# Row scales spread by TensorE, attention pulled forward, and all down units' row maxima between the gate/up steps

## The chip, the cores and the metric

One Trainium2 chip, all 8 cores, each with one batch entry of 256 tokens and its own copy of all weights to load. The time is in device microseconds, of the slowest core, as the median of several runs.

## What is computed

Gated cross attention by autocorrelation, then a gated feed-forward layer whose activations and weights are rounded to 8-bit integers with one scale per row.

```python
# x: (8, 256, 1024), ctx: (8, 256, 1024); Wg, Wu: (2752, 1024), Wd: (1024, 2752)
def autocorrelation(Q, K, V):                      # 8 heads of 128, over axis L = 256
    corr = ifft(fft(q) * conj(fft(k))).real
    w, idx = top_k(corr, 11); w = softmax(w)       # per channel
    out = sum_i w_i * v[min(idx_i + pos, L - 1)]

def ffn(h):
    x = rmsnorm(h) * rmsnorm_weight
    q, s = quant_act(x)                            # round(x / s), s = max|x| / 127 per token
    Wgq, wsg = quant_w(Wg); Wuq, wsu = quant_w(Wu) # s = max|W| / 127 per row
    gate = (q @ Wgq.T) * s * wsg.T;  up = (q @ Wuq.T) * s * wsu.T
    h = silu(gate) * up
    q2, s2 = quant_act(h); Wdq, wsd = quant_w(Wd)
    return (q2 @ Wdq.T) * s2 * wsd.T

x = x + tanh(g_x) * autocorrelation(layernorm(x), ctx, ctx)
x = x + tanh(g_f) * ffn(layernorm(x))
```

## The kernel before

Each engine has its own instruction stream, written out by hand in one `Block`, and the streams meet only in semaphores. What an engine does next is fixed by its own order; an instruction that waits holds everything behind it on that engine.

**The weights** come in 30 units. Units 0 to 21 (`NI` = 22) are 128 rows of the gate and the up matrix (1024 KB; unit 21 is half that), units 22 to 29 (`NK` = 8) are 128 rows of the down matrix (1376 KB). Every unit takes the same way: SyncE loads it into a part of `raw` (`load`, L460), VectorE takes the largest value of each row and from it scale and inverse (`weights` of the vector stream, L817: L803, L809, L815), GpSimd multiplies by the inverse and rounds (L541, L545), TensorE transposes 128x128 blocks of it into one of `T_SLOTS` = 4 PSUM slots (L1111, L1118), ScalarE copies each slot to `wT` or the down tiles (`empty_slot`, L623). A gate/up unit has two slots' worth of blocks, a down unit three. In `raw` lie `GU_SLOTS` = 4 gate/up units, unit u in place u % 4; the down units have places that overlap these, and one more place, in the room of `U` (`raw_range`, L409). Before a load, SyncE waits in `load` until TensorE has transposed the last unit that held any of the place (`raw_before`, L416): unit u + 4 waits for unit u; 23 for 19, 24 and 25 for 21, 26 for 22, 27 for 23, 28 for 24, 29 for 25. SyncE issues the loads in the order 0 to 20, 22, 21, 23 to 29.

**The stages.** First attention, in two halves of the heads, with the first units between its parts on every engine. TensorE does spectra, correlations, `weight_transposes`, `weight_spectra` and four `aggregate` groups; VectorE picks the largest correlations (`largest`, `keep`). Then the token rows are normalised and rounded (`normalised`, `token_scales`) and `queries(t)` transposes the tokens. `Q_AFTER` = 12 units are transposed ahead of the queries.

Then 22 steps, `STEPS`: step n is (t, p), token tile t with pair p of units 2p and 2p + 1. TensorE runs `gate_up` (8 products of 128x512, L1229), which waits until ScalarE has emptied the slots of the pair's units (L1223). VectorE multiplies by the row scales (`gate`, L1010), ScalarE applies silu (L760), GpSimd multiplies gate and up (`multiply`, L601). Last the down products (L1278), VectorE's scaling, the residual and the store.

**What comes between the steps** stands in lists indexed by step. After `gate(n)` VectorE takes the maxima of all units below `MAXED[n]`. After `multiply(n)` GpSimd rounds all below `ROUNDED[n]`. After `gate_up(n)` TensorE transposes all below `TURNED[n]`. After `silu(n)` ScalarE empties the slots of all below `evicted(n)`, which is `TURNED[n]`, or less where `wT` has no room yet. The hidden tiles of token tile 0 are transposed ahead of unit 28, those of tile 1 ahead of unit 29 (`H_AFTER`).

**The PSUM banks** (`WORK`, L174): four banks go round in the order of this list; a product waits until the use four places earlier is emptied.

**The row scales** lie with a row on each partition, and the steps need them along the free dimension, alike on all partitions. TensorE turns the scale columns (`turn`, L1247), ScalarE copies the result and sends it to DRAM (`send_scales`, L642), waits, and loads it back broadcast to all partitions (`spread_scales`, L652). The first such trip holds 12 units, the next ones two or four.

## Time and profile before

| | |
|---|---|
| median of 3 runs | 243.11 us (242.47 to 246.57) |
| the profiled execution | 243.25 us |
| its span, slowest core (core 7) | 241.4 us |
| spans of the cores | 225.4 to 241.4 us |
| busy: TensorE, VectorE, GpSimd, ScalarE | 77%, 69%, 47%, 43% |
| HBM | 40.90 MB read, 174 GB/s over the span |

The span runs from the first to the last instruction of a core; the time of the execution is a little longer. Engines are PE (TensorE), PEld (its weight loads), DVE (VectorE), ACT (ScalarE), POOL (GpSimd), SP (SyncE); a "q" behind a name is the engine's own queue. A busy share is an average over stages that are bound by different things; what a change is worth is read from the stage it is in. Core 7 had the lowest granted TensorE clock, so matmul durations below are longer than on other cores.

### The profile page before, as it was taken

The page shows a single profiled execution, that of the slowest core. Times are in us where ns is not written, and L with a number is a line of the kernel's source. Part 1 is how long each engine was busy: PE and PEld are TensorE (multiplying, and loading weights), DVE is VectorE, ACT ScalarE, POOL GpSimd, SP SyncE. Part 2 cuts the span into 40 slices and gives each one's busy share as a digit, 9 for nine tenths or more (in the row PEclk, how much of TensorE's full clock was granted, in tenths as well). Part 3 has the DMA queues.
Part 4 walks back from the last instruction along what each step waited for, and adds up shares of the span by engine and source line. Part 5 has one row for each costly group of instructions (what it writes and reads, how often), then busy time and mean ns, then how long its engine had stood idle before and what let it go on. Part 6 is the DMA issues. An engine that isn't in the chain of part 4 may idle for free.

```text
span 241.4 us, 3002 instructions; the slowest of 8 cores (225.4 to 241.4 us)
## 1 busy us (share of the span) xinstructions
PE 185.4 (77%) x1088; PEld 107.2 (44%) x1088; DVE 166.1 (69%) x274; ACT 104.7 (43%) x151; POOL 114.4 (47%) x101
## 2 busy tenths in 40 slices
PE   0686994998989999218599349949929779589994
PEld 0135652493544446113265134635506445435573
DVE  0679899999984999810799565668486949984113
ACT  2141566440764305802554074466536292855200
POOL 0018910779459984200398381926545643622120
PEclk9977987688888888655768756877866879979999
DMA  5997999148490502989048917891999960002012
GB/s 142 241 312 267 314 257 324 58 174 217 145 313 26 174 0 76 373 252 248 12 158 205 348 75 254 243 318 38 264 259 342 334 260 0 1 0 58 32 46 87
DMA packets 9162, 43.74 MB, mean 181 GB/s; under 512 B 1418, under 2 KB 2110, under 8 KB 5308
## 3 DMA queue, kind: packets, MB, share of 16 engines
q1 hardware_dynamic: 7904, 40.11, 51.1%
q10 hardware_dynamic: 1244, 3.44, 6.0%
q8 instruction: 9, 0.15, 0.2%
q14 instruction: 5, 0.04, 0.1%
HBM read 40.90 MB, written 1.08 MB: 174 GB/s over the span
## 4 chain that ended last, share of the span: by engine, by line
PE 31%; DMA 26%; DVE 26%; ACT 7%; SPq 4%; issue 3%; POOL 1%; ACTq 0%; DVEq 0%
DVE am L803 11%; DMA raw<-in_wgu 10%; PE work L1278 9%; PE work L1229 6%; DMA raw<-in_wgu_last 4%; PE slots L1111 4%; DMA raw<-in_wd 4%; ACT wT L625 4%; PE work L1182 3%; DMA region<-gu_scales 3%; DMA gu_scales<-turned 3%; DMA wd_scales<-turned 2%; DVE ws L809 2%; PE work L1166 2%; PE work L1175 2%
## 5 line engine op out<-in xcount | busy, mean ns | idle before, releaser
L803 DVE TENSOR_REDUCE am<-raw 128x2 f32<-128x2048 f32 (+2 forms) x28 | 67.1, 2396 | 14.2 <-DMA raw<-in_wgu 4.9
L541 POOL TENSOR_SCALAR raw<-raw,rw 128x1024 f32<-128x1024 f32 x43 | 47.6, 1120 | 37.5 <-DVE rw L815 37.5
L625 ACT ACTIVATE wT<-slots 128x1024 bf16<-128x1024 f16 (+1 forms) x49 | 46.2, 1023 | 21.2 <-PE slots L1111 16.4
L1229 PE MATMUL work<-wT,region 128*128 128x512 bf16 x160 | 49.4, 468 | 5.7 <-ACT region L625 5.7
L1111 PE MATMUL slots<-ident,raw 128*128 128x128 f16 x344 | 28.4, 249 | 5.0 <-ACT wT L625 3.0
L1111 PEld LDWEIGHTS slots<-ident,raw 128*128 128x128 f16 x344 | 25.3, 113 | 12.6 <-issue 5.4
L625 ACT ACTIVATE region<-slots 128x1024 bf16<-128x1024 f16 (+1 forms) x26 | 23.1, 960 | 16.6 <-DMA gu_scales<-turned 5.7
L1229 PEld LDWEIGHTS work<-wT,region 128*128 128x128 bf16 x160 | 17.5, 116 | 28.7 <-issue 26.1
L1010 DVE TENSOR_TENSOR const<-work,region 128x512 f32<-128x512 f32 (+1 forms) x15 | 10.0, 673 | 23.8 <-DMA region<-gu_scales 12.9
L1125 PE MATMUL work<-region,const 128*128 128x512 f32 x28 | 17.5, 773 | 9.7 <-DVE region L827 7.2
L601 POOL TENSOR_TENSOR region<-const 128x256 f32<-128x256 f32 x13 | 9.4, 725 | 28.7 <-ACT const L760 28.5
L760 ACT ACTIVATE const<-const,cols 128x256 f32<-128x256 f32 x13 | 6.6, 511 | 29.5 <-DVE const L1010 29.5
L545 POOL TENSOR_SCALAR raw<-raw,rw 128x2752 f32<-128x2752 f32 (+1 forms) x6 | 13.8, 2302 | 10.9 <-DVE rw L815 10.9
L676 ACT ACTIVATE region<-work 128x512 f32<-128x512 f32 x18 | 10.5, 597 | 19.3 <-PE work L1125 15.5
L1278 PE MATMUL work<-region 128*128 128x512 bf16 (+1 forms) x88 | 16.8, 347 | 0.2 <-ACT region L625 0.2
L1118 PE MATMUL slots<-ident,raw 128*128 128x128 f16 (+1 forms) x132 | 10.8, 242 | 6.9 <-POOL raw L545 6.7
L1125 PEld LDWEIGHTS work<-region,const 128*128 128x128 f32 x28 | 6.1, 236 | 18.4 <-DMA const<-in_const 10.9
L1062 DVE SCALAR_TENSOR_TENSOR const<-work,cols,const 128x512 f32<-128x512 f32 (+1 forms) x5 | 3.2, 644 | 16.0 <-PE work L1278 16.0
L1118 PEld LDWEIGHTS slots<-ident,raw 128*128 128x128 f16 (+1 forms) x132 | 9.3, 109 | 9.3 <-ACT region L625 8.3
L1278 PEld LDWEIGHTS work<-region 128*128 128x128 bf16 x88 | 8.7, 102 | 7.9 <-issue 3.7
L809 DVE TENSOR_SCALAR ws<-am 128x2 f32<-128x2 f32 (+1 forms) x30 | 10.6, 354 | 1.0
L617 POOL TENSOR_TENSOR xl<-xl,const 128x512 f32<-128x512 f32 x3 | 3.8, 1264 | 15.6 <-DVE const L1062 15.6
(105 smaller groups left out, 257.9 us busy)
## 6 DMA issues: line engine op xcount, KB each, us to landing
raw<-in_wgu SPq DMA_DIRECT2D x21, 1024.0 KB, 9.1
raw<-in_wd SPq DMA_DIRECT2D x6, 1376.0 KB, 9.8
region<-in_wd SPq DMA_DIRECT2D x2, 1376.0 KB, 14.2
region<-gu_scales ACTq DMA_DIRECT2D x1, 1536.0 KB, 8.3
region<-gu_scales ACTq DMA_DIRECT2D x5, 256.0 KB, 7.0
region<-in_ctx SPq DMA_DIRECT2D x2, 512.0 KB, 8.3
xl<-in_x SPq DMA_DIRECT2D x4, 256.0 KB, 7.2
region<-region SPq DMA_DIRECT2D x4, 256.0 KB, 6.1
```

Of the source, the lines that this page charges most:

```text
L541: pool.tensor_scalar(raw_gu(u)[:, g, :], raw_gu(u)[:, g, :], rw[:, u, g:g + 1], LOW_MAGIC, ALU.mult, ALU.add).then_inc(rounded_by_pool, 1)
L545: pool.tensor_scalar(t, t, rw[:, u, 0:1], LOW_MAGIC, ALU.mult, ALU.add).then_inc(rounded_by_pool, 1)
L625: act.activation(out_ap, src, ACT.Copy, bias=-HALF_MAGIC).then_inc(slot_free, 1)
L676: act.activation(out_ap, full(act, *name), ACT.Copy).then_inc(freed(*name), 1)
L803: dve.tensor_reduce(am[:, u, 0:n], src, AX_X, ALU.max, apply_absolute_value=True).then_inc(row_max_done, 1)
L809: dve.tensor_scalar(ws[:, u:end, 0:n], am[:, u:end, 0:n], 1.0 / QMAX, 1e-8, ALU.mult, ALU.max).then_inc(row_scale_done, end - u)
L1010: dve.tensor_tensor(gs[n % GS_SLOTS][:, 0:c], bank[:, 0:c], srow[:, p % ROW_PAIRS, 0:c], ALU.mult).then_inc(freed("gu", n), 1)
L1111: mm = pe.transpose(dst[:, blk - b0, :], low(src), ident16[:, :])
L1118: mm = pe.transpose(dst[0:r, blk - b0, :], low(raw_wd(u - NI)[:, blk * P:blk * P + r]), ident16[:, :])
L1125: filled(pe.matmul(use(name, h, i), table(first, i), src[:, i, :], start=True, stop=True), name, h, i)
L1229: mm = pe.matmul(bank, x, w, start=(k == 0), stop=(k == NK - 1))
L1278: mm = pe.matmul(bank, q2[0:n, i, t * P:(t + 1) * P], weights_of[0:n, i, :], start=(i == 0), stop=(i == NI - 1))
```

## The change

- **Row scales.** The turn, the copy to DRAM and the broadcast load are gone. `spread(p)` multiplies a column of scales, broadcast to 128x128 as weights, with the identity: four products fill a bank with the four scale rows of pair p on all partitions. `spread_scales(p)` is one copy of that bank to `srow`, or `wsd_rows` for the down units. Four pairs are spread ahead of the steps, the others after steps 3, 5, ... 15, the down units' in two parts behind the steps.
- **Attention forward.** `Q_AFTER` is 9 and not 12; the order of units and attention parts changes on each engine; `queries(1)` comes after step 3 and not after step 1. VectorE takes one unit more, unit 9, ahead of the second token tile's scales.
- **The lists.** `STEPS`, `MAXED` and `TURNED` are new. `MAXED` reaches 30 at step 20, as before, but starts at 11 and not 13. `TURNED` ends at 27: units 27, 28 and 29 are transposed behind the steps. GpSimd rounds by `MAXED`.
- **The end.** `FINALS` orders the last scalings: a 256-wide part of token tile 1 before the second half of tile 0; hidden tiles 0 are transposed after all steps.

```diff
-Q_AFTER = 12
+Q_AFTER = 9
-STEPS = ([(0, p) for p in range(6)] + [(1, 0), (1, 1), (0, 6), (1, 2), (1, 3), (0, 7), (0, 8), (1, 4), (0, 9), (1, 5),
-         (0, 10)] + [(1, p) for p in range(6, PAIRS)])
-MAXED = [13, 14, 15, 16, 17, 18, 19, 20, 21, 22, 23, 24, 25, 25, 26, 27, 27, 28, 28, 29, 30, 30]
-ROUNDED = MAXED[:-2] + [29, 30]
-TURNED = [12, 12] + MAXED[:-2]
-TURNED[-1] = 29
+STEPS = [(0, 0), (0, 1), (0, 2), (0, 3), (1, 0), (0, 4), (1, 1), (0, 5), (1, 2), (1, 3), (0, 6), (1, 4), (0, 7), (1, 5),
+         (0, 8), (1, 6), (0, 9), (0, 10), (1, 7), (1, 8), (1, 9), (1, 10)]
+MAXED = [11, 12, 13, 14, 15, 16, 17, 18, 19, 20, 21, 22, 23, 23, 24, 25, 26, 27, 28, 29, 30, 30]
+TURNED = [9, 9, 9, 10, 10, 11, 12, 13, 14, 15, 16, 17, 18, 19, 21, 22, 22, 23, 24, 25, 26, 27]
-H_AFTER = (28, 29)
+H_AFTER = (27, 28)
+Q_STEP = 3
-SENT = [(0, 12), (12, 14), (14, 16), (16, 18), (18, 20), (20, 22), (22, 26), (26, 30)]
-SENT_AT = {2: 1, 4: 2, 6: 3, 8: 4, 10: 5, 15: 6}
-SPREAD_AT = {3: 1, 5: 2, 7: 3, 9: 4, 11: 5, 16: 6}
-DOWN = [(0, 0), (1, 0), (0, 1), (1, 1)]
+SPREAD_AT = {3: 4, 5: 5, 7: 6, 9: 7, 11: 8, 13: 9, 15: 10}
+SPREAD_FIRST = 4
+FINALS = [(("down", 0, 0), 0, 0, 4 * P), (("down", 1, 0), 1, 0, 4 * P), (("down", 1, 1), 1, 4 * P, 2 * P),
+          (("down", 0, 1), 0, 4 * P, 4 * P), (("last",), 1, 6 * P, 2 * P)]
...
         @block.gpsimd
             weights(5)
             key_products(0)
             held_products(0)
-            weights(8)
+            weights(6)
             key_products(1)
             held_products(1)
-            weights(12)
+            weights(Q_AFTER)
...
+            weights(Q_AFTER + 1)
             for n in range(len(STEPS)):
                 multiply(n)
-                weights(ROUNDED[n])
+                weights(MAXED[n])
...
         @block.scalar
+            def spread_scales(p):
+                if ROW_PAIRS <= p < PAIRS:
+                    wait_emptied(act, "gu", step_of(1, p - ROW_PAIRS))
+                if p < PAIRS:
+                    dst = srow[:, p % ROW_PAIRS, :]
+                else:
+                    dst = wsd_rows[:, (p - PAIRS) * 4 * P:(p - PAIRS + 1) * 4 * P]
+                c = 3 * P if p == PAIRS - 1 else 4 * P
+                act.activation(dst[:, 0:c], full(act, "sc", p)[:, 0:c], ACT.Copy).then_inc(freed("sc", p), 1)
...
             weights(Q_AFTER)
-
-            send_scales(0)
+            for p in range(SPREAD_FIRST):
+                spread_scales(p)
             for t in range(NT):
                 act.wait_ge(round_scale_done, t + 1)
...
             for n in range(len(STEPS)):
                 silu(n)
-                if n in SENT_AT:
-                    send_scales(SENT_AT[n])
                 if n in SPREAD_AT:
                     spread_scales(SPREAD_AT[n])
                 weights(evicted(n))
-                if n == len(STEPS) - 2:
-                    hidden_tiles(0)
-            send_scales(7)
+            hidden_tiles(0)
+            weights(H_AFTER[1])
+            spread_scales(PAIRS)
             hidden_tiles(1)
-            spread_scales(7)
             weights(UNITS)
+            spread_scales(PAIRS + 1)
...
         @block.vector
             keep(0)
             products(1)
-            weights(7)
+            weights(5)
+            correlations(1)
             weighted(0)
-            correlations(1)
             largest(1)
             keep(1)
             residual(0, 0)
+            weights(6)
+            residual(0, 1)
+            weights(7)
+            weighted(1)
             weights(9)
-            weighted(1)
-            residual(0, 1)
-            weights(12)
...
-                k = max(0, p - 5)
-                dve.wait_ge(rows_in[k], 16)
+                wait_emptied(dve, "sc", p)
...
         @block.tensor
             weights(3)
             held(1)
+            correlations(1)
             weight_transposes(0)
             weight_spectra(0)
-            weights(4)
-            correlations(1)
             weights(5)
             pe.wait_ge(agg_in, 16)
             aggregate(0, 0)
-            weights(7)
+            aggregate(0, 1)
             weight_transposes(1)
             weight_spectra(1)
-            aggregate(0, 1)
-            weights(8)
+            weights(6)
             aggregate(1, 0)
             aggregate(1, 1)
             weights(Q_AFTER)
...
+            def spread(p):
...
+                pe.wait_ge(row_scale_done, columns[-1][0] + 1)
+                bank = use("sc", p)
+                for n, (u, g) in enumerate(columns):
+                    mm = pe.matmul(bank[:, n * P:(n + 1) * P], ws[:, u, g:g + 1].broadcast_to([P, P]), ident,
+                                   start=True, stop=True)
+                filled(mm, "sc", p)
+
+            for p in range(SPREAD_FIRST):
+                spread(p)
             queries(0)
-            gate_up(0)
-            gate_up(1)
-            queries(1)
-            for n in range(2, len(STEPS)):
+            for n in range(len(STEPS)):
                 gate_up(n)
-                if n in SENT_AT:
-                    turn(SENT_AT[n])
+                if n == Q_STEP:
+                    queries(1)
                 weights(TURNED[n])
-                if n == len(STEPS) - 2:
-                    hidden_tiles(0)
+                if n in SPREAD_AT:
+                    spread(SPREAD_AT[n])
+            hidden_tiles(0)
...
-            turn(len(SENT) - 1)
+            weights(H_AFTER[1])
+            spread(PAIRS)
             filled(down(use("down", 0, 0), 0, 0, wdT_0), "down", 0, 0)
             hidden_tiles(1)
-            weights(UNITS)
+            weights(H_AFTER[1] + 1)
             filled(down(use("down", 1, 0), 1, 0, wdT_0), "down", 1, 0)
+            weights(UNITS - 2)
             bank = use("down", 0, 1)
             down(bank[:, 0:2 * P], 0, 4, wdT_1)
+            filled(down(use("down", 1, 1)[:, 0:2 * P], 1, 4, wdT_1), "down", 1, 1)
+            weights(UNITS)
+            spread(PAIRS + 1)
             filled(down(bank[:, 2 * P:4 * P], 0, 6, wdT_2), "down", 0, 1)
-            filled(down(use("down", 1, 1)[:, 0:2 * P], 1, 4, wdT_1), "down", 1, 1)
             filled(down(use("last")[:, 0:2 * P], 1, 6, wdT_2), "last")
```

## Rows read from the trace of the kernel before

**Rows 1.** The page's busy time: share of the span, instructions.
```profile
PE 185.4 (77%) x1088; PEld 107.2 (44%) x1088; DVE 166.1 (69%) x274; ACT 104.7 (43%) x151; POOL 114.4 (47%) x101
```

**Rows 2.** Cores: span and mean granted clock.
```profile
core 5: 226.0 us, clock 0.917
...
core 7: 241.4 us, clock 0.795
```

**Rows 3.** VectorE in order of time: start, us, line, operation, count [idle before, releaser].
```profile
99.81 2.29 DVE L803 TENSOR_REDUCE am<-raw 128x2 f32<-128x2048 f32 x1 [0.76 <-DMA raw<-in_wgu]
...
116.28 1.29 DVE L1010 TENSOR_TENSOR const<-work,region 128x512 f32<-128x512 f32 x2 [12.89 <-DMA region<-gu_scales]
...
136.70 2.29 DVE L803 TENSOR_REDUCE am<-raw 128x2 f32<-128x2048 f32 x1 [2.93 <-DMA raw<-in_wgu]
...
139.34 0.69 DVE L1010 TENSOR_TENSOR const<-work,region 128x512 f32<-128x512 f32 x1
...
212.56 0.56 DVE L1010 TENSOR_TENSOR const<-work,region 128x384 f32<-128x384 f32 x1
```

**Rows 4.** The chain that ended last: start, us, what.
```profile
126.37 10.31 DMA raw<-in_wgu
...
141.13 1.03 ACT wT L625
...
142.21 1.95 PE slots L1111 x16
144.16 3.41 PE work L1229 x8
...
148.66 10.51 DMA raw<-in_wgu_last
```

**Rows 5.** Waits of SyncE's queue: total us, times, longest.
```profile
SPq L465 <- PE slots L1111: 101.7, 16, 24.6
```

**Rows 6.** Groups by line and shape: busy us, mean ns | idle before.
```profile
L803 DVE TENSOR_REDUCE am<-raw 128x2 f32<-128x2048 f32 x21 | 47.8, 2276 | 5.4 <-DMA raw<-in_wgu 4.9 <-DVE region L845 0.5
...
L803 DVE TENSOR_REDUCE am<-raw 128x1 f32<-128x2752 f32 x6 | 18.1, 3013 | 4.5 <-DMA raw<-in_wd 4.5
...
L625 ACT ACTIVATE wT<-slots 128x1024 bf16<-128x1024 f16 x47 | 44.8, 1031 | 21.2 <-PE slots L1111 16.4 <-DMA gu_scales<-turned 3.6 <-ACT turned L647 1.1
...
L676 ACT ACTIVATE region<-work 128x512 f32<-128x512 f32 x18 | 10.5, 597 | 19.3 <-PE work L1125 15.5 <-PE work L1166 2.3 <-PE work L1159 1.5
...
L760 ACT ACTIVATE const<-const,cols 128x256 f32<-128x256 f32 x13 | 6.6, 511 | 29.5 <-DVE const L1010 29.5
```

**Rows 7.** TensorE in order of time, columns as in rows 3.
```profile
48.37 4.51 PE L1150 MATMUL work<-const,region 128*128 128x128 f32 x32
...
66.79 1.27 PE L1159 MATMUL work<-const,region 128*128 128x128 f32 x8 [0.76 <-ACT region L707]
...
78.91 4.44 PE L1175 MATMUL work<-region,const 128*128 128x512 f32 x8
...
129.64 2.27 PE L1229 MATMUL work<-wT,region 128*128 128x512 bf16 x8
```

**Rows 8.** The weight loads into `raw`, issue to landing.
```profile
DMA to landing us min/median/max: 4.8/9.1/16.1
```

**Rows 9.** Windows: us, PE, PEld, DVE, ACT, POOL busy (count), clock, DMA, GB/s.
```profile
116.00:213.00 97.00, 72.68 (x512) 42.73 (x511) 71.71 (x87) 49.20 (x70) 53.67 (x48) 0.76 0.60 193
140.00:142.00 2.00, 0.00 (x0) 0.00 (x0) 2.00 (x2) 1.54 (x3) 2.00 (x3) 0.50 0.16 60
```

**Rows 10.** ScalarE in order of time, columns as in rows 3.
```profile
93.36 7.45 ACT L625 ACTIVATE wT<-slots 128x1024 bf16<-128x1024 f16 x8 [12.83 <-PE slots L1111]
```

**Rows 11.** TensorE in the last stretch, columns as in rows 3.
```profile
212.64 6.54 PE L1278 MATMUL work<-region 128*128 128x512 bf16 x22
...
222.56 7.62 PE L1278 MATMUL work<-region 128*128 128x512 bf16 x44 [0.17 <-ACT region L625]
230.11 2.68 PE L1278 MATMUL work<-wT,region 128*128 128x256 bf16 x22
```

More of the change, by code:

```diff
@@ L227, in program @@
         rw = sb("rw", [P, UNITS, 2])
-        turned = [sb(f"turned{k}", [24, P]) for k in range(2)]
         gs_2 = sb("gs_2", [P, 4 * P])
@@ L321, in program @@
         wd_in = [sem(f"wd_in{n}") for n in range(WD_RING)]
-        scales_out = [sem(f"scales_out{k}") for k in range(len(SENT))]
-        rows_in = [sem(f"rows_in{k}") for k in range(len(SENT))]
         result_out = sem("result_out")
@@ L607, in multiply, with add @@
                                        ALU.mult).then_inc(hidden_done, 1)
+            weights(Q_AFTER + 1)
             for n in range(len(STEPS)):
                 multiply(n)
[L611 to L614 removed]
+                weights(MAXED[n])
+            def add(n):
+                _, t, first, c = FINALS[n]
                 pool.wait_ge(down_scaled, n + 1)
[L616 to L617 removed]
+                d = slice(first, first + c)
+                pool.tensor_tensor(xl[:, t, d], xl[:, t, d], o[n % 2][:, 0:c], ALU.add).then_inc(added_by_pool, 1)
+            weights(UNITS - 2)
+            add(0)
+            weights(UNITS)
+            for n in range(1, len(FINALS) - 1):
+                add(n)
         @block.scalar
@@ L1048, in _, with scale_down @@
             rounded(1)
+            def scale_down(n):
+                name, t, first, c = FINALS[n]
+                wait_emptied(dve, "sc", PAIRS + first // (4 * P))
+                if n >= 2:
+                    dve.wait_ge(added_by_pool, n - 1)
+                dve.scalar_tensor_tensor(out=o[n % 2][:, 0:c], in0=full(dve, *name)[:, 0:c], scalar=one(s2g, t),
+                                         in1=wsd_rows[:, first:first + c], op0=ALU.mult, op1=ALU.mult).then_inc(down_scaled, 1)
+                if n < 2:
+                    dve.wait_ge(down_scaled, n + 1)
+                    dve.sem_inc(freed(*name), 1)
+            dve.wait_ge(out_scale_done, NT)
+            weights(UNITS - 2)
+            scale_down(0)
+            weights(UNITS)
             u, t = UNITS - 1, raw_wd(NK - 1)[:, LAST_SPLIT:I]
@@ L1052, in _ @@
             dve.tensor_scalar(t, t, rw[:, u, 0:1], LOW_MAGIC, ALU.mult, ALU.add).then_inc(rest_rounded, 1)
[L1054 to L1079 removed]
+            for n in range(1, len(FINALS)):
+                scale_down(n)
+            n, (_, t, first, c) = len(FINALS) - 1, FINALS[-1]
+            dve.wait_ge(down_scaled, n + 1)
+            d = slice(first, first + c)
+            dve.tensor_tensor(xl[:, t, d], xl[:, t, d], o[n % 2][:, 0:c], ALU.add).then_inc(added_by_dve, 1)
         @block.tensor
```

101 lines of the change are left out of this document (20 added, 81 removed).

## The prediction

> **What bounds the kernel now.** I read the busy shares first [rows 1]: PE 77%, DVE 69%, no engine full, so waits and order set the end. Then the cores [rows 2]: core 7 is slowest at 241.4 us with a mean granted clock of 0.795, core 5 takes 226.0 at 0.917. The metric is the slowest core, so I work on core 7. Its run took 243.25 us, 1.85 beyond the span (243.25 - 241.4) and 0.14 above the median of 243.11; the sum is made against 243.25.
>
> Then VectorE in order of time [rows 3]. It runs the maxima almost without a gap until about 102, then waits 12.89 us for the first row scales on their way through DRAM, and starts the gate/up steps at 116.28. The last step's product starts at 212.56, so the 21 intervals take 96.3 us, 4.6 each. The third line of the group is the important one: in step 5 the maxima of unit 17 wait 2.93 us for their load. Next the chain [rows 4]: a load of 10.31 us, maxima 2.30, the gate product and silu, the eviction of a slot 1.03, transposes 1.95, a gate_up of 3.41, transposes 1.07, and at 148.66 the next load. 126.37 to 148.66 is 22.3 us for four units, the ring of `GU_SLOTS`. SyncE waits 101.7 us for transposes [rows 5]: every load from unit 4 on waits in `load` until TensorE has transposed the unit that held the buffer.
>
> **The lead of the maxima over the buffers.** Here the hand-written lists count. Unit u+4 loads once unit u is transposed. Before, step n takes the maximum of unit n+12 (`MAXED`), and TensorE transposes unit n+8, whose buffer that is, in step n-2 (`TURNED`). Two steps lie between the issue of a load and its use, and unit 17 still came 2.93 us late. After, step n takes unit n+10. Its buffer holds unit n+6, which `TURNED` = 9, 9, 9, 10, 10, 11, 12, 13... gives to step n+1 (for n = 3, to step 3). So VectorE in step n waits for a load that TensorE triggers one step later. It is no deadlock, as gate_up(n+1) may run before gate(n+1), but the whole load is exposed, and what the wait holds back is gate(n+1), then its silu, then ScalarE's evictions, then TensorE's next transposes. The down units are alike: 23, 24, 26, 27, 28 and 29 are maxed in steps 14, 15, 17, 18, 19, 20, and their buffers (19, 21, 22, 23, 24, 25) are transposed in those same steps. Before, unit 29's buffer was free in step 16 for use in step 20.
>
> **Prices** [rows 4, 6, 7, 8]. A unit's maximum is 2.28, with scale and inverse 2.6 (136.70 to the next gate product at 139.34); a down unit's 3.01, so 3.3. The eviction of a tile is 1.03, in a run 0.94 (8 in 7.45, rows 10), so 1.9 a unit, 2.6 for a down unit with its short third tile. Silu 0.5, gate product 0.7. A gate_up takes 2.3 running and 3.4 after a pause, a unit's 16 transposes 1.1, the 22 of a down unit 1.5. From issue to landing a load takes 4.8 at least, 9.1 in the median [rows 8]. The median holds while loads queue behind one another; in a ring that stalls the queue is empty, so I take 5.3 and keep 4.8 and 9.1 as ends. For a down unit, 1376 KB for 1024, I take 6.3, between 5.3 and 5.3 x 1.34 = 7.1.
>
> The page "DMA: Bandwidth & Descriptors" of the Trainium skill (Anatomy of one DMA) puts a DMA at 2.0 us plus bytes over 436 GB/s: an estimate of 4.4 us for 1 MB, where the trace's shortest is 4.8; about nine loads stand in series below, so the end would come 8 us sooner by it.
>
> **Scales by TensorE (added and removed).** A spread is four 128x128 fp32 products by ones-wide weights. Nearest row: L1150, 32 records in 4.51 us, two a product of that size [rows 7], so 1.1 for a pair at the 0.76 clock of the steps [rows 9]; the ends are 0.8 at full clock and 1.7 at 0.50. The copy out is a 128x512 PSUM eviction on ScalarE, 0.60 [rows 6]. 13 spreads are 14 us of TensorE, 7.8 of ScalarE. Removed: the 12.89 wait, eight small turns and their copies, 16 DMAs on ScalarE's queue.
>
> **Attention pulled forward.** VectorE starts the second half's correlations two units (5.2 us) earlier but then stands about 3.9 for the first half's weight spectra, now behind `correlations(1)` on TensorE. TensorE also does `aggregate(0, 1)` ahead of the second half's transposes, so these start at 67.3 and not 66.8 [rows 7]. The last weighted products then free `aggregate(1, 0)` at 75.8, not 78.9, and its aggregates, 13.7 us as before, end at 89.6. ScalarE's evictions then start 3.0 earlier and are 6 tiles, not the 8 that run from 93.36 to 100.8 [rows 10]: 95.9; four spreads to 98.2, the first tokens 99.3, their transposes and eviction 101.4. gate_up(0) starts there instead of 109.5, and the first gate product at 104.7 instead of 116.28. That is 11.6 us gained, with 3 units (7.8 us) of maxima left for later.
>
> **The steps.** gate_up 0 to 3, then `queries(1)` (now after step 3), end at 112.3. ScalarE waits in order for `queries(1)`, so silu(0) ends at 115.1, with its table load of 1.3. gate(3) needs the first hidden product, 115.9. Unit 9 is transposed at 113.4, so load 13 lands at 118.8, its maximum ends at 121.4. From here, times at the end of gate(n):
> - gate(5): silu(3) 117.1, spread 0.6, eviction of unit 9 1.9, gate_up(5) 3.1, transposes 1.1, load 14 5.3, maximum 2.6, gate 0.7: 132.4. gate(6) 137.0 (load 15 issued 128.4).
> - gate(7) = gate(6) + 0.5 + 1.9 + 3.4 + 1.1 + 5.3 + 2.6 + 0.7 = 152.5; gate(8), whose load follows a spread, a gate_up and transposes later (4.5), 157.0.
> - gate(9) = gate(7) + 0.5 + 0.6 + 1.9 + 0.5 + 5.3 + 2.6 + 0.7 = +12.1, 164.6. gate(10) = gate(8) + 0.5 + 1.9 + 2.6 + 1.1 + 5.3 + 2.6 + 0.7 = +14.7, 171.7. gate(11) 176.7; gate(12), a half-size unit, +12.8, 184.5.
> - gate(13) 188.5; load 23 issued 191.4, gate(15) 201.7; loads 24 and 25 go together, gate(17) 209.7.
> - gate(18) = load 26 issued 208.1 + 6.3 + 3.3 + 0.7 = 218.4; gate(19) = gate(17) + 0.7 + 2.6 + 0.6 + 6.3 + 3.3 + 0.7 = 223.9; gate(20) = gate(18) + 14.0 = 232.4; gate(21) = gate(19) + 14.0 = 237.9.
>
> So the steps take 237.9 - 104.7 = 133 us where they took 96, 6.3 each.
>
> **The end.** Before, 28.8 us lie from the last gate product to the end. After, three down units (27, 28, 29) and the first token tile's hidden transposes still follow it. Two silus, unit 26's and the hidden tiles' evictions, unit 27, a spread: down(0, 0) starts at 245.5; it takes 6.3 after a pause: 251.8. Hidden tiles and unit 28 with eviction 3.3, down(1, 0) 4.8, two quarters 5.2, unit 29 and a spread 2.7, two quarters 5.2: 273.0 (all products from [rows 11]). Scale, add, and store 3.2: 276.2. With 1.85 beyond the span: **278 us**.
>
> **Rivals.**
> - *The lead costs nothing* (same or slightly slower, 4%): if landings came within the step, as most maxima before did not wait, the steps would keep 4.6 each, or 96 plus 7.8 for the three late units. 104.7 + 96 to 104 + 38.3 for the end + 1.85 is 241 to 249. Against it: 2.93 us of wait with a lead of two steps.
> - *The round trip is what counts* (faster, 5%): 11.6 us earlier start, the late maxima hidden in the 25 us that VectorE idled in the steps (97.00 less 71.71, rows 9), an end only 3 us longer: 243.3 - 11.6 + 3 = 235. It decides if the exposed part of load plus cascade stays under 0.4 us a step. For it: those idle gaps. Against: TensorE cannot trigger load n+10 before step n+1.
> - *A milder ring* (13%): loads at 4.8, no pause prices on gate_up (3 x 1.1), evictions overlapped with half the waits (6 x 1): 278 - 4.5 - 3.3 - 6 = 264; down to 258 if the end costs half of the added 9.5.
> - *A harder ring* (20%): 9.1 us loads on nine links add 34; half of that 17, so 295.
> - *A cold TensorE*: rows show 3.41 after a pause and 2.27 running [rows 4, 7], with a granted clock of 0.50 (1.2 GHz) while TensorE stood from 140 to 142 [rows 9]. Five further gate_ups in the ring at 3.4 are +5.5: 284 (10%). "TensorE: Matmul & The Clock Gate" of the Trainium skill (HAM oscillation) describes a loop that waits for DMA and so restarts at 1.2 GHz each time; with a pause in every pair that is what this ring would do.
>
> **How the numbers follow.** The forecast of 278 with its neighbours holds 48%; with the milder, harder and cold cases slower is 91%. About 2% (4.9 us) is what a measurement of this kernel can tell from no change: faster 5%, same 4%. The range of 258 to 295 runs from the mild to the hard case; the rest lies mostly above and with the two rivals near 240.
>
> **What would show it.** Right: VectorE's maxima L803 wait for DMA in nearly every step, 60 us or more in total against 9.4 for the two large shapes [rows 6]; idle ScalarE and POOL behind gate products; first gate product near 105; last near 238; no engine above 70%; 38 us after it. Wrong: maxima that never wait (then the lead was enough), or a TensorE full through the steps (then the spreads count), or a first gate product past 110.

## The result, and the profile after

The changed kernel takes 285.42 us in the median of 4 executions (283.36 to 289.77), the kernel before 243.03 us (242.47 to 246.57) beside it. The ratio is 1.173, with a 95% interval of 1.158 to 1.189: slower, by 42.4 us. The forecast was 278 us in a range of 258 to 295. In some executions the cores of one die are granted a lower clock and the time is some per cent longer; "comparable executions" below are those without that.

The profiled execution took 284.43 us with a span of 282.6 on core 5, so 1.83 lie beyond the span, against 1.85 before. Spans below are compared with 241.4 [rows 2]. First the page of the kernel after: its head, busy time, and the 40 slices of TensorE, VectorE, the granted clock and the DMA engines.

```profile
span 282.6 us, 3185 instructions; the slowest of 8 cores (276.4 to 282.6 us)
...
PE 205.3 (73%) x1182; PEld 125.2 (44%) x1182; DVE 166.2 (59%) x273; ACT 109.4 (39%) x156; POOL 115.0 (41%) x102
...
PE   0689649899799959774077593758838483699985
...
DVE  0678998499776939542804444655276699824102
...
PEclk9999986998868867867568568575867768569999
DMA  5989963094210570406107338520884646000002
```

VectorE has the same 166 us of work as before [rows 1]; its share falls from 69% to 59%, since the span is longer. TensorE has 19.9 us more, and still a smaller share. Nothing got full, and everything got longer: between slices 15 and 34 (106 to 240 us) VectorE, TensorE and the DMA engines each run in bursts with holes between them. Such a page is that of a loop in which each waits for the next.

The waits say for what. This view lists, for each engine and line, what it waited for: total us, times, longest.

```profile
POOL raw L531 <- DVE rw L794: 66.9, 14, 12.4
...
ACT const L741 <- DVE const L988: 53.8, 12, 13.0
DVE am L782 <- DMA raw<-in_wgu: 36.1, 9, 12.0
...
PE work L1201 <- ACT wT L622: 26.1, 5, 12.3
...
DVE am L782 <- DMA raw<-in_wd: 8.1, 4, 6.1
...
DVE am L782 <- DMA region<-in_wd: 4.8, 1, 4.8
```

The longest waits stand at the top, but they are not the cause. POOL waits for row scales, ScalarE for the gate product, TensorE for ScalarE's evictions; all of them end at VectorE, and VectorE in its maxima (L782, L803 before) ends at the loads. With 4.2 us for the half-size last unit, the maxima wait 36.1 + 8.1 + 4.8 + 4.2 = 53 us for DMA, against 14 before (5.4 less 0.5, 4.5, and 4.3 for the half-size unit; the first two from [rows 6]).

The same in order of time on VectorE, columns as in [rows 3]:

```profile
106.54 0.69 DVE L988 TENSOR_TENSOR const<-work,region 128x512 f32<-128x512 f32 x1 [5.19 <-PE work L1201]
...
120.93 2.29 DVE L782 TENSOR_REDUCE am<-raw 128x2 f32<-128x2048 f32 x1 [2.26 <-DMA raw<-in_wgu]
...
132.67 2.29 DVE L782 TENSOR_REDUCE am<-raw 128x2 f32<-128x2048 f32 x1 [8.21 <-DMA raw<-in_wgu]
...
152.32 2.29 DVE L782 TENSOR_REDUCE am<-raw 128x2 f32<-128x2048 f32 x1 [11.97 <-DMA raw<-in_wgu]
...
203.16 3.02 DVE L782 TENSOR_REDUCE am<-raw 128x1 f32<-128x2752 f32 x1 [6.10 <-DMA raw<-in_wd]
...
243.70 0.56 DVE L988 TENSOR_TENSOR const<-work,region 128x384 f32<-128x384 f32 x1
```

The wait of 12.89 for row scales [rows 3] is gone, and the first gate product starts at 106.54 instead of 116.28: 9.7 us gained. The last one starts at 243.70 instead of 212.56. So the 21 intervals take 137.2 us where they took 96.3. From there to the end it is 38.9 instead of 28.8. The ledger of the span is -9.7 + 40.9 + 10.1 = 41.3, against 282.6 - 241.4 = 41.2.

One turn of the loop, from the chain that ended last (start, us, what):

```profile
151.70 5.07 DMA raw<-in_wgu
...
156.79 2.30 DVE am L782
...
159.11 0.18 DVE ws L788
...
159.43 0.70 DVE gs L988
...
160.15 0.51 ACT gs L741
160.66 1.83 ACT wT L622 x2
...
162.63 3.57 PE work L1201 x8
166.20 1.25 PE slots L1084 x16
...
167.46 5.02 DMA raw<-in_wgu
```

Every piece was there before too. What is new is that a step's own load stands in the same row: the load is issued when TensorE has transposed a unit, the maximum needs the load, the gate product stands behind the maximum on VectorE, silu and the evictions behind that, and the transposes that issue the next load come last. From load to load it takes 167.46 - 151.70 = 15.8 us, for two steps and their two units, 7.9 us a unit. Before, 22.3 us passed for four units, 5.6 each [rows 4].

### The profile page after: what moved, and what is told of

It is laid out like the page before. It is cut to its first block, busy times and chain, and to the rows that moved or that the text cites. A ratio compares the mean times of both kernels' runs of the same rounds, so it can differ in the third digit from the quotient of the medians.

```text
span 282.6 us, 3185 instructions; the slowest of 8 cores (276.4 to 282.6 us)
## 1 busy us (share of the span) xinstructions
PE 205.3 (73%) x1182; PEld 125.2 (44%) x1182; DVE 166.2 (59%) x273; ACT 109.4 (39%) x156; POOL 115.0 (41%) x102
## 4 chain that ended last, share of the span: by engine, by line
PE 44%; DMA 20%; DVE 17%; ACT 12%; SPq 3%; issue 3%; POOL 0%; DVEq 0%; ACTq 0%
DMA raw<-in_wgu 12%; PE work L1201 12%; DVE am L782 8%; PE work L1251 7%; ACT wT L622 7%; DMA raw<-in_wd 5%; PE work L1148 3%; PE slots L1091 3%; PE slots L1084 3%; PE work L1155 3%; PE work L1139 3%; PE work L1151 3%; DMA region<-in_wd 2%; PE work L1123 2%; ACT region L622 2%
## 5 line engine op out<-in xcount | busy, mean ns | idle before, releaser
L782 DVE TENSOR_REDUCE am<-raw 128x2 f32<-128x2048 f32 (+2 forms) x28 | 67.2, 2400 | 49.2 <-DMA raw<-in_wgu 36.1
L1201 PE MATMUL work<-wT,region 128*128 128x512 bf16 x160 | 54.2, 504 | 27.3 <-ACT wT L622 26.1
L1201 PEld LDWEIGHTS work<-wT,region 128*128 128x128 bf16 x160 | 18.4, 121 | 54.5 <-issue 54.1
L1084 PE MATMUL slots<-ident,raw 128*128 128x128 f16 x344 | 27.8, 248 | 5.9 <-ACT wT L622 4.4
L622 ACT ACTIVATE region<-slots 128x1024 bf16<-128x1024 f16 (+1 forms) x26 | 22.8, 960 | 15.9 <-PE slots L1186 11.2
L1228 PE MATMUL work<-const,ws 128*128 128x128 f32 x102 | 17.2, 329 | 0.0
L1091 PE MATMUL slots<-ident,raw 128*128 128x128 f16 (+1 forms) x132 | 12.2, 250 | 5.9 <-ACT region L622 5.7
L591 POOL TENSOR_TENSOR region<-const 128x256 f32<-128x256 f32 x14 | 10.2, 727 | 14.8 <-ACT const L741 14.7
L608 POOL TENSOR_TENSOR xl<-xl,const 128x512 f32<-128x512 f32 (+1 forms) x4 | 4.5, 1131 | 28.6 <-DVE const L1034 28.6
L1098 PEld LDWEIGHTS work<-region,const 128*128 128x128 f32 x28 | 6.5, 249 | 21.0 <-DMA const<-in_const 11.4
L1228 PEld LDWEIGHTS work<-const,ws 128*128 128x128 f32 x102 | 15.5, 237 | 0.2
L1251 PE MATMUL work<-region 128*128 128x512 bf16 (+1 forms) x88 | 15.2, 326 | 0.2 <-ACT region L622 0.2
```

The source lines that it names most:

```text
L591: pool.tensor_tensor(hid[:, t, c0:c1].rearrange("p (u c) -> p u c", u=2), v[:, :, 0, :], v[:, :, 1, :], ALU.mult).then_inc(hidden_done, 1)
L622: act.activation(out_ap, src, ACT.Copy, bias=-HALF_MAGIC).then_inc(slot_free, 1)
L782: dve.tensor_reduce(am[:, u, 0:n], src, AX_X, ALU.max, apply_absolute_value=True).then_inc(row_max_done, 1)
L1084: mm = pe.transpose(dst[:, blk - b0, :], low(src), ident16[:, :])
L1091: mm = pe.transpose(dst[0:r, blk - b0, :], low(raw_wd(u - NI)[:, blk * P:blk * P + r]), ident16[:, :])
L1098: filled(pe.matmul(use(name, h, i), table(first, i), src[:, i, :], start=True, stop=True), name, h, i)
```

## Experiments

Names used below. The **lead** is the number of steps between the one that transposes a unit, which frees its buffer, and the one that takes the maximum of the unit loaded into it. The **lag** is the number of steps between a unit's maximum and its transposes. The ring has four buffers, so for gate/up units lead and lag make four together. Before, they were 2 and 2. In the changed kernel they are -1 and 5 (a lead of 0 or 1 for the down units 23 to 29). My theory was that the lead makes the loss. The rivals were the two other parts of the change (spreads by TensorE, attention pulled forward) and the new end.

**1. The order repaired on TensorE's side.** The changed kernel, but the transposes follow each maximum by two steps (lead 2, lag 2, from unit 12 on); maxima, spreads, attention and end are left.

```diff
-TURNED = [9, 9, 9, 10, 10, 11, 12, 13, 14, 15, 16, 17, 18, 19, 21, 22, 22, 23, 24, 25, 26, 27]
+TURNED = [9, 9, 9, 11, 13, 14, 15, 16, 17, 18, 19, 20, 21, 22, 23, 23, 24, 25, 26, 27, 27, 27]
```

> The changed kernel with one list altered: TensorE transposes each unit about three steps earlier (TURNED = 9, 9, 9, 11, 13, 14, 15 ... 27), so that in step n the maximum's buffer has been free since step n-2, as in the kernel before. Maxima, spreads, attention and the end stay. Lead theory: the steps fall from 6.5 us to 4.6-5.0 us each, last gate product near 207-213 instead of 243.7, the end stays 38 us long, so 245-252 us; VectorE's wait for loads falls from 49 us to under 12. Rival, TensorE's extra 14 us of spreads set the pace: little changes, 275 us or more. Rival, the rate of the loads: also 275 or more.

Measured: 240.67 us (234.47 to 243.08, 4 executions) against 242.78 (239.77 to 246.01) for the kernel before on the same chip. I had expected 245 to 252. The steps take 93.2 us, 4.4 each, and the maxima wait 8.3 us for full-size units and 0.3 for the half-size one. The view by line and shape:

```profile
L782 DVE TENSOR_REDUCE am<-raw 128x2 f32<-128x2048 f32 x21 | 47.9, 2279 | 9.0 <-DMA raw<-in_wgu 8.3 <-DVE region L824 0.5 <-DVE region L879 0.2
L782 DVE TENSOR_REDUCE am<-raw 128x1 f32<-128x2752 f32 x6 | 18.1, 3011 | 0.1
```

One list of 22 numbers is worth 285.4 - 240.7 = 45 us, more than the whole loss. The spreads, the pulled-forward attention and the new end are all still in this kernel, so none of them makes it by itself.

**2 to 4. The order repaired on VectorE's side, one step at a time.** The changed kernel with its maxima one, two and three steps later (lead 0, 1, 2), the transposes untouched.

```diff
-MAXED = [11, 12, 13, 14, 15, 16, 17, 18, 19, 20, 21, 22, 23, 23, 24, 25, 26, 27, 28, 29, 30, 30]
+MAXED = [10, 11, 12, 13, 14, 15, 16, 17, 18, 19, 20, 21, 22, 23, 23, 24, 25, 26, 27, 28, 29, 30]   # late1
+MAXED = [10, 10, 11, 12, 13, 14, 15, 16, 17, 18, 19, 20, 21, 22, 23, 23, 24, 25, 26, 27, 28, 29]   # late2
+MAXED = [10, 10, 10, 11, 12, 13, 14, 15, 16, 17, 18, 19, 20, 21, 22, 23, 23, 24, 25, 26, 27, 28]   # late3
```

> The changed kernel with the maxima of VectorE (and the rounding of GpSimd) one step later, MAXED = 10, 11, 12 ... 30: the load is triggered in the step that uses it, lead 0 and not -1. Lead theory: each exposed wait shrinks by the part of a step that lies between two triggers, so the time lies between the changed kernel and the one before, 255-270 us. Rival, lateness of the maxima itself is the cost (units 10 to 29 are started later, so the end moves back): 285 us or more.

> The same, two steps later, MAXED = 10, 10, 11 ... 29: lead +1, and the last unit's maximum comes behind the steps. Lead theory: 244-256 us, below the one-step kernel although every maximum is taken later. Rival, the maxima should come as early as possible: above 285 us.

> The changed kernel with the maxima three steps later: lead +2, that of the kernel before; units 28 and 29 come behind the steps. Lead theory: VectorE's wait for loads under 8 us, but nothing more to gain, and one more maximum behind the steps: 236-246 us, no better than two steps later. Rival, every step of lead gives another 20 us: 225 us or less.

Steps are counted from the start of the first gate product to the start of the last, and the last column from there to the end. The last three columns are of the profiled execution, the waits those of the whole span.

| kernel | lead | median (lowest), us | before beside it | maxima wait for loads | steps | after the last gate |
|---|---|---|---|---|---|---|
| changed | -1 | 285.42 (283.36) | 243.03 | 53.2 | 137.2 | 38.9 |
| late1 | 0 | 257.82 (256.94) | 242.78 | 29.3 | 111.2 | 38.0 |
| late2 | 1 | 238.13 (232.34) | 242.78 | 11.4 | 91.5 | 37.9 |
| late3 | 2 | 250.56 (249.11) | 240.83 | 2.1 | 94.2 | 48.6 |

By comparable executions the ratio of late1 to the kernel before is 1.066 (1.037 to 1.095), that of late2 0.966 (0.937 to 0.994, so its size is uncertain), that of late3 1.043 (1.033 to 1.053). A lead more gives 28 us, then 20 more (26 and 25 by the lowest executions); the wait for loads falls by 24 and 18, and the steps by 26 and 20. So the dose and the answer go together, and both follow the wait. late1 fell inside what I had expected (255 to 270), late2 below it (244 to 256), late3 above it (236 to 246).

late3 shows the other wall. It has hardly any wait for loads left, and is slower again, because now the maxima of the down units come too late for TensorE: units 23 to 26 are maxed one step before their transposes, a lag of 1, where late2 has 2. In its order of time on TensorE the transposes of down units wait for the rounded weights:

```profile
196.24 2.64 PE L1091 MATMUL slots<-ident,raw 128*128 128x128 f16 x22 [6.50 <-POOL raw L535]
...
224.50 2.64 PE L1091 MATMUL slots<-ident,raw 128*128 128x128 f16 x22 [5.79 <-POOL raw L535]
```

TensorE's waits of this kind are 17.5 us in 5 pieces, and the stretch after the last gate product, behind which the maxima of units 28 and 29 now stand, grows from 37.9 to 48.6. Maxima may be too early for the loads or too late for the transposes.

**5 and 6. The spread by TensorE alone.** The kernel before with its row scales spread by TensorE; order of attention, of units and of steps as before.

```diff
-SENT_AT = {2: 1, 4: 2, 6: 3, 8: 4, 10: 5, 15: 6}
-SPREAD_AT = {3: 1, 5: 2, 7: 3, 9: 4, 11: 5, 16: 6}
+SPREAD_AT = {3: 6, 5: 7, 7: 8, 9: 9, 11: 10, 15: PAIRS}
+SPREAD_FIRST = 6
...
+                for n, (u, g) in enumerate(columns):
+                    mm = pe.matmul(bank[:, n * P:(n + 1) * P], ws[:, u, g:g + 1].broadcast_to([P, P]), ident,
+                                   start=True, stop=True)
```

> The kernel before with only the row scales changed: spread by TensorE (six pairs ahead of the steps, then after steps 3, 5, 7, 9, 11, 15 and at the end), no trip through DRAM. Its lists, its attention order and its Q_AFTER of 12 stay. Theory: the 12.9 us wait ahead of the first gate product becomes 4-6 us (6.6 us of spreads on TensorE, copies of 3.5 us on ScalarE), the steps stay near 4.6 us, so 5-8 us faster: 235-239 us. Rival, TensorE's spreads cost in the steps what the start gives: 243 us or more.

> The fastest kernel so far once more, with more rounds against the kernel before, for an interval: the kernel before with the spread alone, 230.9 us against 242.8. Theory, the trip through DRAM was 12.9 us of the path and the spreads give most of it back as gain: ratio 0.95 to 0.97. Rival, the first figure was a lucky set of executions: ratio above 0.98.

Measured: 230.86 us (226.88 to 235.79, 4 executions) against 242.78, and on another chip 236.63 (232.82 to 240.44, 8 executions) against 244.65 (12 executions): 0.951 and 0.967 of the kernel before, by the medians of all executions. I had expected 235 to 239, then a ratio of 0.95 to 0.97. It beats both kernels, and no other of the study is clearly better. The busy time of the first, and its six first spreads on TensorE:

```profile
PE 179.3 (79%) x1182; PEld 109.0 (48%) x1182; DVE 165.3 (73%) x274; ACT 109.4 (48%) x156; POOL 114.3 (51%) x101
```

```profile
95.93 5.81 PE L1233 MATMUL work<-const,ws 128*128 128x128 f32 x48
```

Six spreads in 5.81 us take the place of a wait of 12.89 us [rows 3]. The first gate product starts at 108.5 instead of 116.3, which is 7.8 us. The steps take 89.3 instead of 96.3, another 7.0. Gone from them are waits in which TensorE and its weight loads stood until VectorE had the scales for a small turn. In the kernel before:

```profile
PEld work L1256 <- DVE ws L809: 14.0, 6, 4.8
...
PE work L1256 <- DVE ws L809: 10.9, 4, 4.2
```

But the two figures, 7.8 and 7.0, compare core 7 at a granted clock of 0.795 with core 7 at 0.923, and cores differ by that much within one execution. Three of the four cores of the kernel before that ran at 0.910 to 0.917 (core 5 is in [rows 2]):

```profile
core 0: 225.4 us, clock 0.914
...
core 2: 226.6 us, clock 0.910
core 3: 234.9 us, clock 0.911
```

Two of the four of this kernel that come nearest, at 0.923 to 0.931:

```profile
core 0: 222.0 us, clock 0.931
...
core 7: 225.9 us, clock 0.923
```

In the mean of the four, the first gate product comes at 107.5 instead of 112.7, and the steps take 87.6 instead of 87.9, though TensorE waited 7.8 to 13.2 us for scales in the kernel before. So at a like clock the earlier start holds, with 5.2 us, and no gain in the steps is shown. Part of the rest is not the spread's doing: from 60 to 80 us, where both kernels do the same attention work, core 7 had a clock of 0.81 before and 0.96 here. Whether the shorter waits also let the cores keep a higher clock is open.

**7 and 8. The lead spoiled in a kernel that has nothing else of the change.** The kernel of experiment 5 with its transposes later: first by three steps (lead -1, lag 5), then by one (lead 1, lag 3). The pulled-forward attention and the changed end are absent here.

```diff
-TURNED = [12, 12] + MAXED[:-2]
-TURNED[-1] = 29
+TURNED = [12, 12, 12, 12, 12, 13, 14, 15, 16, 17, 18, 19, 20, 21, 22, 23, 24, 25, 25, 26, 28, 29]   # turned_late
+TURNED = [12, 12, 12, 13, 14, 15, 16, 17, 18, 19, 20, 21, 22, 23, 24, 25, 25, 26, 27, 27, 28, 29]   # turned_late1
```

> The converse: the kernel before with the spread alone (230.9 us), of which only the list of TensorE's transposes is altered to run three steps later (TURNED = 12, 12, 12, 12, 12, 13, 14, 15 ...), so gate/up units 16 to 21 are loaded one step after the step that takes their maximum; the down units keep leads of 0 to 2. Its attention, end and Q_AFTER stay those of before. Lead theory: steps 4 to 13 go from about 4.3 to 7-8 us each, 252-265 us, and VectorE waits 25 us or more for loads. Rival, the stall belongs to the new STEPS, attention or the late queries(1): under 236 us.

> The kernel before with the spread alone (230.9 us), TensorE's transposes one step later. In the ring of four units the steps from a buffer's release to the next maximum (the load's share) and the steps from a maximum to the transposes (the rounding's share) add to four: 2 and 2 there, 1 and 3 here; in the changed kernel -1 and 5. Theory of a balance: one step for the load is 4.4 us where loads take 5-8, so 232-240 us. Rival, fewer steps of lead always cost some 17 us each as from 1 to -1: 245 us or more; rival, two steps were more than needed and the rounding gains: under 229 us.

Measured: turned_late takes 273.02 us (266.91 to 276.65, 5 executions) against 240.83 before on the same chip; the profiled execution is the one of 266.91. Its maxima wait 52.3 us for loads, the steps take 126.4 us. The loss is thus made anew, by one list, in a kernel without the rest of the change. I had expected 252 to 265. The rest is in the down units:

```profile
174.89 3.02 DVE L780 TENSOR_REDUCE am<-raw 128x1 f32<-128x2752 f32 x1 [10.88 <-DMA raw<-in_wd]
...
193.42 3.02 DVE L780 TENSOR_REDUCE am<-raw 128x1 f32<-128x2752 f32 x1 [13.37 <-DMA raw<-in_wd]
```

My expectation took these units to keep a lead of 0 to 2. But this kernel's order of steps takes units 23 and 24 in steps 11 and 12, and their buffers hold units 19 and 21, which its list gives to steps 12 and 14: leads of -1 and -2, and the two longest waits of the trace. A lead has to be counted unit by unit.

turned_late1 takes 234.75 us (227.89 to 236.84, 6 executions) against 241.16, 0.973; the maxima wait 12.0 us against 6.7. A lead of 1 can't be told from a lead of 2 here (the lowest executions are 227.89 and 226.88), as in experiments 1 and 3.

**9. What a spread costs.** The kernel of experiment 5 with the four products of every spread done twice.

```diff
+                for _ in range(2):
+                    for n, (u, g) in enumerate(columns):
```

> The kernel before with the spread alone, each spread's four products done twice into the same bank: 14 us more work for TensorE, the same result. Price theory: 6.6 us lie on the way to the first gate product and the rest partly beside other work, so 237-245 us against 230.9. Rival, spreads are hidden: under 234 us.

Measured: 242.03 us (237.46 to 247.32, 4 executions) against 240.83; the ratio of comparable executions is 0.989 (0.984 to 0.994). On core 0, the slowest here, TensorE has 188.4 us of work against 174.5 on the same core in experiment 5, so 13.9 more, 11.2 of it in the spreads. The first spreads now are:

```profile
98.36 10.94 PE L1234 MATMUL work<-const,ws 128*128 128x128 f32 x96
```

That is 10.94 for 5.81, 5.1 more, and on core 0 the first gate product comes at 116.31 against 108.26, 8.1 later. On that core the spreads began at 98.36 against 96.90, so 1.5 of the 8.1 were there ahead of them, and 1.5 more are not explained. In the mean of the eight cores the first gate product comes 5.8 us later, and the steps take 89.5 instead of 86.5. So a spread costs its 0.9 to 1.0 us on the path ahead of the steps, and about half of that inside them (3.0 us for six). The changed kernel's seven spreads in the steps, 3.5 us at this price, aren't where its 41 went.

**10. Fewer spreads ahead.** The kernel of experiment 5 with four spreads first, and those of pairs 4 and 5 behind steps 0 and 1, as experiment 9 seemed to ask for.

```diff
-SPREAD_AT = {3: 6, 5: 7, 7: 8, 9: 9, 11: 10, 15: PAIRS}
-SPREAD_FIRST = 6
+SPREAD_AT = {0: 4, 1: 5, 3: 6, 5: 7, 7: 8, 9: 9, 11: 10, 15: PAIRS}
+SPREAD_FIRST = 4
```

> The kernel before with the spread alone, but only four of its pairs ahead of the steps, pairs 4 and 5 after steps 0 and 1. Theory: two spreads (2.2 us of TensorE, 1.2 of ScalarE) leave the way to the first gate product, 227-230 us. Rival, the start is hidden behind VectorE's maxima: 230-232 us.

Measured: 233.64 us (226.85 to 237.2, 5 executions) against 241.16, 0.969. That isn't to be told from 0.951 and 0.967; the expected 227 to 230 was not reached, and the run is inconclusive on anything smaller.

**11. Attention pulled forward, with a good lead.** The kernel of experiment 5 with the changed kernel's order of attention and of unit transposes ahead of the steps.

```diff
-            weights(8)
+            weights(6)
...
+            correlations(1)
-            weights(4)
-            correlations(1)
...
-            weights(7)
+            aggregate(0, 1)
-            aggregate(0, 1)
-            weights(8)
+            weights(6)
```

> The kernel before with the spread alone plus the changed kernel's order of units and attention parts on all engines (second correlations ahead of the first half's weight spectra, aggregate(0, 1) ahead of the second half's transposes, fewer units between), with Q_AFTER still 12. My prediction had this order end attention 3 us earlier. Theory: 227-231 us. Rival, from comparing core 5 with core 5, where the aggregates end at 91.6 after and 89.2 before: nothing gained, or 2-3 us lost, 231-235 us.

Measured: 246.34 us (239.75 to 247.96, 6 executions) against 240.83, where 227 to 231 was expected. The two comparable executions, 239.75 and 240.14, are no faster than the kernel before (240.33 in the median of five), while the two of the spread alone are 226.88 and 227.67: this part costs, and I had taken it for a gain. The first gate product comes at 119.2 on the slowest core instead of about 108; the steps (89.0) and the end (29.7) are as in experiment 5. VectorE and TensorE in order of time:

```profile
97.46 2.29 DVE L780 TENSOR_REDUCE am<-raw 128x2 f32<-128x2048 f32 x1 [10.34 <-DMA raw<-in_wgu]
```

```profile
101.51 2.11 PE L1087 MATMUL slots<-ident,raw 128*128 128x128 f16 x16 [6.26 <-POOL raw L536]
```

It is the same mechanism in another place. Only six units are transposed ahead of the last aggregates instead of eight, so the buffers come free late, and this kernel needs twelve units ahead of its first step. That is read from the trace; no run gives it back the two units. The changed kernel needs only ten there, and has no such wait ahead of its steps. The order itself gave little: the last aggregates end at 90.1 here, at 91.0 in experiment 5.

**12. The rest of the repaired kernel's loss.** Experiment 1 ends 38.9 us after its last gate product, the kernel before 28.8. Here it gets more of the down transposes and the first token tile's hidden transposes inside the steps.

```diff
-TURNED = [9, 9, 9, 10, 10, 11, 12, 13, 14, 15, 16, 17, 18, 19, 21, 22, 22, 23, 24, 25, 26, 27]
+TURNED = [9, 9, 9, 11, 13, 14, 15, 16, 17, 18, 19, 20, 21, 22, 23, 23, 24, 25, 27, 27, 28, 29]
-H_AFTER = (27, 28)
+H_AFTER = (28, 29)
...
+                if n == len(STEPS) - 2:
+                    hidden_tiles(0)
```

> The changed kernel with the transposes two steps ahead (240.7 us) and also up to unit 28 inside the steps (TURNED ends 27, 27, 28, 29), hidden tiles 0 transposed in step 20, as in the kernel before. Theory: the 38 us from the last gate product to the end fall to 29-31, the steps stay, so 231-235 us. Rival, the end is long for the new order of the down products: 239 us or more.

Measured: 238.81 us (236.13 to 241.18, 10 executions) against 241.16; the ratio is 0.995 (0.987 to 1.004), where 231 to 235 us was expected. The end became shorter, 34.4 for 38.9, but the steps took 96.4 for 93.2:

```profile
198.29 1.88 PE L1217 MATMUL slots<-ident,region 128*128 128x128 f16 x14 [5.32 <-ACT region L622]
```

TensorE waits for ScalarE's evictions, which stand behind a silu. Of 4.5 us, 3.2 were given back in front of the last gate product. The profiled execution had granted clocks of 0.81 to 0.84 on all eight cores, where the spread alone had 0.92 to 0.95. How much of the distance between the two kernels is clock was not taken apart further.

## Why the prediction was right, and where it was off

**The lead: right.** The step "VectorE in step n waits for a load that TensorE triggers one step later" decides the result, by experiments 1 to 4 and 7. The chain runs as it was described: load, maximum, gate product, silu, evictions, gate_up, transposes, load. The table has the forecast's points beside the trace; gate(n) stands for the end of that gate product.

| point | forecast | measured |
|---|---|---|
| last aggregates of attention end | 89.6 | 91.5 |
| gate_up(0) starts | 101.4 | 102.9 |
| gate(0) starts | 104.7 | 106.5 |
| gate(5) | 132.4 | 136.0 |
| gate(7) | 152.5 | 155.6 |
| gate(10) | 171.7 | 175.8 |
| gate(15) | 201.7 | 207.2 |
| gate(18) | 218.4 | 225.5 |
| gate(21) | 237.9 | 244.3 |
| end of the span | 276.2 | 282.6 |
| gate(0) starts, to gate(21) ended | 133.2 | 137.7 |
| gate(21) ended, to the end | 38.3 | 38.3 |
| kernel | 278 | 284.4 (median 285.4) |

Single terms fit within 1 us: gate(5) to gate(7) was worked out as 20.1 and took 19.6, gate(8) to gate(10) as 14.7 and took 15.7 (175.8 less 160.1).

**Attention pulled forward: mis-sized.** That the last aggregates end at 89.6 was a gain of 3.0; they ended at 91.5, against 92.6 before, which is 1.1. The term that failed stood ahead of it: the correlations of the second half waited 4.02 us for VectorE, and the aggregate that the weighted products were to free at 75.8 started at 76.41 and took 5.77, not 4.44 as in [rows 7]. TensorE in order of time:

```profile
41.91 6.27 PE L1123 MATMUL work<-const,region 128*128 128x128 f32 x32 [4.02 <-DVEq L827]
...
76.41 5.77 PE L1148 MATMUL work<-region,const 128*128 128x512 f32 x8 [1.58 <-DVE region L879]
...
102.93 10.70 PE L1201 MATMUL work<-wT,region 128*128 128x512 bf16 x32 [1.21 <-ACT region L622]
```

gate_up(0) came 1.5 late by this, and the first gate product 1.8. Experiment 11 says more: the move is no gain by itself in a kernel with a good lead, and where twelve units are needed ahead, it costs.

**The steps: 4.5 us short** (137.7 less 133.2). Three terms were too small. One is the first load on the chain: put at 5.3, it took 6.32. The two later loads of 1 MB took 5.07 and 5.02, which goes the other way.

```profile
126.32 6.32 DMA raw<-in_wgu
```

The load of a down unit was put at 6.3, between 5.3 and 7.1; on the chain they took 6.20, 6.99 and 6.83. And the 3.4 of a gate_up "after a pause" was charged three times, while six ran at 3.17 to 3.57 against 2.27 running, 3.6 us more in sum than three at 3.4 (20.6 - 6 x 2.27 = 7.0, less 3.4). The 16 transposes behind four of the six also took 1.25 to 1.72 where 1.1 was charged. Not all of these lie on the path, so together they can explain the miss, and no run proves that they are all of it. Three of the six, in TensorE's order of time:

```profile
142.86 3.48 PE L1201 MATMUL work<-wT,region 128*128 128x512 bf16 x8 [12.28 <-ACT wT L622]
146.16 1.22 PE L1084 MATMUL slots<-ident,raw 128*128 128x128 f16 x16
147.21 1.30 PE L1228 MATMUL work<-const,ws 128*128 128x128 f32 x8
148.34 2.27 PE L1201 MATMUL work<-wT,region 128*128 128x512 bf16 x8
...
162.63 3.57 PE L1201 MATMUL work<-wT,region 128*128 128x512 bf16 x8 [1.23 <-ACT wT L622]
...
178.34 3.57 PE L1201 MATMUL work<-wT,region 128*128 128x512 bf16 x8 [5.70 <-ACT wT L622]
```

**The cold TensorE: partly there.** The windows of the whole steps and of two microseconds shortly behind the wait of 12.28, columns as in [rows 9]:

```profile
107.00:240.00 133.00, 86.62 (x541) 52.74 (x539) 75.44 (x92) 46.96 (x66) 56.13 (x51) 0.69 0.43 152
144.00:146.00 2.00, 2.00 (x6) 0.76 (x5) 0.00 (x0) 0.00 (x0) 0.00 (x0) 0.50 0.00 0
```

The granted clock is 0.69 in the mean, where it was 0.76, and 0.50 (1.2 GHz) while TensorE works again after standing. The same engine does the same 8 products in 2.27 us a few microseconds later. The Trainium skill ("TensorE: Matmul & The Clock Gate", HAM oscillation) describes a loop whose every round starts at the low clock after a wait for data. This trace agrees, with six slow gate_ups in the steps. It follows the ring's stall rather than causing it: with the lead repaired (experiment 1) the mean clock of its steps is 0.78 (107 to 200 us) and VectorE's waits for loads are down to 8.6 us. That the 284 of this rival is what was measured is partly chance: it added 5.5 us for slow gate_ups, they took 3.6 more than charged, and the later start and the loads made up the rest.

**The spreads: a little dearer.** 1.1 us a spread, 14 in all, was forecast from L1150; the page has 102 records of 13 spreads in 17.2 us, 1.3 each, and a single spread takes 1.16 to 1.31 us running, 1.9 to 2.0 after a pause (1.30 at 147.21 above). That was inside the stated ends of 0.8 to 1.7 in the mean, and experiment 9 puts the price on the path at about the whole spread ahead of the steps and half of it inside them.

**The end: right.** 38.3 us from the last gate product's end, as worked out, by three more down units and the hidden transposes behind it.

**What would show it.** Two of the signs missed, though the mechanism held. VectorE's waits for loads were to be 60 us or more; they are 53. No engine was to be above 70%; TensorE has 73%. That sign did not fit the forecast's own terms: 185.4 us before and 14 of spreads are 199 in 276, or 72%. The first and last gate products were to be near 105 and 238; they came at 106.5 and 243.7.

**The rivals.** "The lead costs nothing" (241 to 249) fell in experiments 1 and 7. "The round trip is what counts" (235) is wrong for this kernel and near for its part: the spread alone gives 231 to 237, and the changed kernel did start its steps 9.7 us sooner. The harder ring needed loads of 9.1 us; on the chain those of 1 MB took 5.0 to 6.3. The milder ring needed evictions hidden in the waits; the chain has them behind silu, 1.83 a unit.

## What to carry to other kernels

In a ring of buffers whose engines each follow a list written by hand, count for every unit the steps from the release of its buffer to the first use of what is loaded into it, and the steps from there to the next release; the two make the depth of the ring, and both have to be enough. Here leads of -1, 0 and 1 gave 285, 258 and 238 us. A lead of 1 did as well as one of 2, but maxima so late that the down units had a lag of 1 gave 251. Pulling work forward on one engine's list is free only up to the release that another engine's list gives. And a wait whose releaser is a DMA asks who issued the DMA and what that one waited for, before it is called bandwidth: here the DMA engines were busy 43% of the steps.

## What the runs showed that I had not expected

**The stall evens out the cores.** Before, the spans of the cores lay 16 us apart (225.4 to 241.4) and their mean granted clocks between 0.795 and 0.917. In the changed kernel they are 6 us apart:

```profile
core 5: 282.6 us, clock 0.781
...
core 7: 276.4 us, clock 0.779
```

All eight have 0.78 to 0.79. So the kernel lost more on cores that ran at a high clock: core 5 went from 226.0 to 282.6, 56.6 us, where the span of the slowest core grew by 41.2. The other stalled kernel, turned_late, has its cores within 7 us too (258.1 to 265.1), at clocks of 0.85 to 0.87.

**The loads on the chain.** On the chain of core 5 the loads took 5.0 to 6.3 us for 1 MB, 6.2 to 7.0 for 1376 KB and 3.2 for the half-size unit, from issue to landing; over the chains of all eight cores 4.7 to 6.3, 5.7 to 9.0 and 3.2 to 3.6. By the Trainium skill ("DMA: Bandwidth & Descriptors", Anatomy of one DMA), whose fit is of DMAs issued from GpSimd where these come from SyncE, an estimate is 4.4, 5.2 and 3.2 us. The measured ones decide for the two larger sizes.

**A small product's round trip at the start is dear.** Six spreads in a row at 5.81 us, where 12.89 us of latency were, bring the first gate product 5.2 us forward at a like clock. This is the one part of the change that is worth keeping.
